# GpSimd splits the first input tile of four units of the first 1x1 convolution

**Profiler page.** One profiled execution on the slowest core, in us unless ns is written; L12 is line 12 of the kernel. 1 busy time (PEld: TensorE's weight loads), 2 busy tenths in 40 slices (PEclk: granted clock), 3 DMA queues, 4 the chain that ended last, 5 costly groups with the idle time before them and its releaser, 6 DMA issues.

```text
span 272.7 us, 4022 instructions
## 1 busy us (share of the span) xinstructions
PE 266.3 (98%) x1485; PEld 249.6 (92%) x1485; DVE 237.9 (87%) x403; ACT 200.9 (74%) x299; POOL 38.3 (14%) x38
## 2 busy tenths in 40 slices
PE   8999999999999999999999999999999999999993
PEld 4788886999999969897999999999999999999992
DVE  1888998999999769699899798998998997979794
ACT  3887976689778669589785856976967939483785
POOL 0000032000000049985002002002002000000010
PEclk9999999999999999999999999999999999999999
DMA  7999925000000010000000000050050050505287
GB/s 252 405 421 418 422 97 202 2 0 2 0 0 1 2 38 0 4 0 0 2 0 0 4 0 0 2 236 0 2 236 0 1 238 0 238 24 212 118 325 267
DMA packets 8019, 28.45 MB, mean 104 GB/s; under 512 B 1088, under 2 KB 4544, under 8 KB 7232
## 3 DMA queue, kind: packets, MB, share of 16 engines
q1 hardware_dynamic: 7712, 27.80, 25.7%
q10 hardware_dynamic: 288, 0.40, 0.4%
HBM read 15.35 MB, written 12.85 MB: 103 GB/s over the span
## 4 chain that ended last, share of the span: by engine, by line
PE 93%; DVE 4%; ACT 2%; issue 0%; ACTq 0%
PE ps L1223 36%; PE ps L1209 21%; PE ps L1212 10%; PE ps L1191 9%; PE ps L1185 5%; PE ps L1170 4%; PE ps L1277 2%; DVE x L1011 2%; PE ps L1271 2%; PE ps L1293 2%; ACT x L675 2%; PE ps L1321 0%; DVE x L1053 0%; DVE x L1073 0%; DVE t2f L1061 0%
## 5 line engine op out<-in xcount | busy, mean ns | idle before, releaser
L608 ACT ACTIVATE x<-x,shift 128x784 f32<-128x784 f32 x32 | 30.0, 947 | 14.2 <-DVE x L1011 14.0
L1011 DVE SCALAR_TENSOR_TENSOR x<-ps,scale,x 128x784 f32<-128x784 f32 x32 | 32.2, 1026 | 0.7 <-PE ps L1212 0.6
L1223 PE MATMUL ps<-vh,wu0h 128*128 128x364 f32 (+1 forms) x96 | 32.3, 336 | 0.1
L1223 PE MATMUL ps<-vh,wu0l 128*128 128x364 f32 (+1 forms) x96 | 32.0, 333 | 0.0
L1223 PE MATMUL ps<-vh,wu1l 128*128 128x364 f32 (+1 forms) x96 | 32.0, 333 | 0.0
L1223 PE MATMUL ps<-vh,wu1h 128*128 128x364 f32 (+1 forms) x96 | 31.9, 333 | 0.0
L1016 DVE TENSOR_TENSOR xl<-x,xh 128x784 fp32r<-128x784 f32 x28 | 26.7, 988 | 6.0 <-ACT xh L615 6.0
L1223 PE MATMUL ps<-vl,wu0h 128*128 128x364 f32 (+1 forms) x96 | 30.8, 334 | 0.0
L1053 DVE SCALAR_TENSOR_TENSOR x<-ps,scal,x 128x784 f32<-128x784 f32 x28 | 28.7, 1024 | 0.1
L763 DVE TENSOR_TENSOR xl<-x,xh 128x392 fp32r<-128x392 f32 x45 | 22.9, 558 | 4.4 <-ACT xh L431 4.4
L431 ACT ACTIVATE xh<-x 128x392 fp32r<-128x392 f32 x45 | 21.2, 523 | 6.5 <-DMA x<-x_dram 5.1
(11 more groups left out here) (226 smaller groups left out, 716.9 us busy)
## 6 DMA issues: line engine op xcount, KB each, us to landing
x<-x_dram SPq DMA_DIRECT2D x12, 784.0 KB, 7.6
out_dram<-x SPq DMA_DIRECT2D x5, 1568.0 KB, 5.1
x<-x_dram SPq DMA_DIRECT2D x14, 196.0 KB, 4.4
out_dram<-x SPq DMA_DIRECT2D x7, 392.0 KB, 3.2
out_dram<-x SPq DMA_DIRECT2D x2, 784.0 KB, 3.6
raw<-w_dram SPq DMA_DIRECT2D x1, 1088.0 KB, 5.1
raw<-w_dram SPq DMA_DIRECT2D x1, 576.0 KB, 8.6
raw<-w_dram SPq DMA_DIRECT2D x2, 256.0 KB, 2.9
```

The costliest lines, as they stand in the source:

```text
L608: nc.scalar.activation(x_quad(q, c), x_quad(q, c), ACT.Relu, bias=shift3[:, c:c + 1]).then_inc(x1_ready, 1)
L1011: nc.vector.scalar_tensor_tensor(x_quad(q, c), ps[:, bank:bank + 2, 0:N], scale3[:, c:c + 1], x_quad(q, c), ALU.mult, ALU.add).then_inc(s_ ...
L1223: return nc.tensor.matmul(by_row(ps[:, bank, 0:N])[:, :, a:RW - b], wu[part][:, TILE[k] + dw, :], by_row(v[:, k, :])[:, :, b:RW - a], star ...
```

**Timings so far.**

- median of three runs: 274.44 us
- the profiled execution: its own time, its span: 274.43 us, 272.7 us
- PE, DVE, ACT, POOL busy: 266.3, 237.9, 200.9, 38.3 us
- 20 to 40 us: PE busy, granted clock: 20.0 us, 1.00
- VectorE low half in the first stage (L763, 392 columns), mean: 558 ns
- VectorE bn_stats of a unit (L768, 392 columns), mean: 561 ns
- VectorE low half in the second block (L1016, 784 columns), mean: 988 ns
- GpSimd low half (L343): 392 columns, 784 columns: 1033 ns, 1916 ns
- GpSimd sums of weights L349, L350, L351: 1022, 1607, 1020 ns

**Task.**

```python
def _L0_conv_ref(x, w1, b1, g1, be1, w2, b2, g2, be2, w3, b3, g3, be3, residual_scale):
    out = jax.nn.relu(_bn(_conv(x, w1, b1, 1, 0), g1, be1))      # 512 -> 128, 1x1
    out = jax.nn.relu(_bn(_conv(out, w2, b2, 1, 1), g2, be2))    # 128 -> 128, 3x3
    out = _bn(_conv(out, w3, b3, 1, 0), g3, be3)                 # 128 -> 512, 1x1
    out = jax.nn.softplus(residual_scale)[0] * out
    return jax.nn.relu(x + out)

def _L1_conv_ref(x, w1, w2, w3, bias1b, bias2a, bias2b, bias3a, bias3b, rscale, rbias):
    out = _conv(x, w1, 'VALID') + bias1b[0]
    out = _conv(out + bias2a[0], w2, 'SAME') + bias2b[0]
    out = _conv(out + bias3a[0], w3, 'VALID') + bias3b[0]
    return jax.nn.relu(out * rscale[0] + rbias[0] + x)
```

**Modification.** For units 8, 10, 12 and 14 GpSimd makes both halves of tile 0: a copy once the tile has landed and the buffer is free, then, after VectorE's three low halves of the unit, the subtraction. TensorE takes tiles 1, 2 and 3 of these units first and tile 0 last, each in three passes. The other units are as before.

```diff
+        FIRST_HALVED = (8, 10, 12, 14)
...
         @block.gpsimd
...
+            for u in FIRST_HALVED:
+                pool.wait_ge(*landed(u))
+                pool.wait_ge(conv1_done, u - XS + 1)
+                high, low = (half[:, 0, :] for half in xs0[u % XS])
+                chain(nc.gpsimd.tensor_copy(high, x[:, u, 0, :]))
+                pool.wait_ge(xtl_ready, halves0(u, CT - 1))
+                split_low(low, x[:, u, 0, :], high).then_inc(first_tile_ready, 1)
             pool.wait_ge(w0u_loaded, 16)
             pool.wait_ge(xtl_ready, halves0(U - 1, CT - 1))
...
-                for i, c in enumerate((1, 0, 3, 2) if u == 0 else (0,)):
-                    pe.wait_ge(*tile_landed(u, c))
-                    last = nc.tensor.matmul(ps[:, bank, 0:N], raw[:, c, :], x[:, u, c, :], start=i == 0, stop=u == 0 and i == CT - 1)
+                if u not in FIRST_HALVED:
+                    for i, c in enumerate((1, 0, 3, 2) if u == 0 else (0,)):
+                        pe.wait_ge(*tile_landed(u, c))
+                        last = nc.tensor.matmul(ps[:, bank, 0:N], raw[:, c, :], x[:, u, c, :], start=i == 0, stop=u == 0 and i == CT - 1)
                 if u > 0:
-                    for c in range(1, CT):
-                        pe.wait_ge(xtl_ready, halves0(u, c))
+                    tiles = (1, 2, 3, 0) if u in FIRST_HALVED else (1, 2, 3)
+                    for c in tiles:
+                        if c == 0:
+                            pe.wait_ge(first_tile_ready, FIRST_HALVED.index(u) + 1)
+                        else:
+                            pe.wait_ge(xtl_ready, halves0(u, c))
                         h, l = xs0[u % XS][0][:, c, :], xs0[u % XS][1][:, c, :]
                         for i, (a, v) in enumerate(((wa0[0], h), (wa0[1], h), (wa0[0], l))):
-                            last = nc.tensor.matmul(ps[:, bank, 0:N], a[:, c, :], v, start=False, stop=c == CT - 1 and i == 2)
+                            last = nc.tensor.matmul(ps[:, bank, 0:N], a[:, c, :], v, start=len(tiles) == CT and c == 1 and i == 0, stop=c == tiles[-1] and i == 2)
```

More of the change, by code:

```diff
@@ L177, in build @@
             sem(n) for n in ("xth_ready", "xtl_ready"))
-        conv1_done, y1_ready, stats_done = (sem(n) for n in ("conv1_done", "y1_ready", "stats_done"))
+        conv1_done, y1_ready, stats_done, first_tile_ready = (sem(n) for n in ("conv1_done", "y1_ready", "stats_done", "first_tile_ready"))
         var_ready, std_ready, recip_ready, bn_ready, mean_ready, eps_added, rest_ready = (
```

**Effect.** Slower: a run takes 1.2% more time than it did.

The change made the kernel slower: 278.06 us median (277.07 to 278.36, six runs) against 274.43 us; ratio 1.0122, 95% interval 1.0110 to 1.0135. The six runs fall into two groups, 277.07 and 277.20 us, and 278.03 to 278.36 us; the profiled execution took 277.07 us, so the trace shows 2.6 of the 3.6 us. What the four longer executions add is taken up with the experiments.

The account below looks back on a forecast made before the run. Conv2's start was taken to hang on GpSimd's chain, not TensorE alone: collisions add 1.5 to 1.8 us, less 0.18 us of slack, so some 1.3 to 1.6 us later; 275.7 us predicted, between 274.3 and 276.6.

Parts of the forecast that it names:

- this path: Before conv2: VectorE finishes unit 15 later, GpSimd's chain and ScalarE's square root follow, conv2 starts 1.3 to 1.6 us later.
- the right side: Whole kernel: slower by over 0.2% was given 0.72, within 0.2% 0.23, faster by over 0.2% 0.05.
- Each collision loses 0.5 to 0.6 us, 1.5 to 1.8 us in all: Behind units 10, 12 and 14, GpSimd's and VectorE's subtractions overlap about 0.6 us, delaying GpSimd's chain 1.5 to 1.8 us.
- Only GpSimd's subtraction was counted: First 1x1 stage: collisions were priced from GpSimd's new subtraction of 392 columns, 1.03 us; its copies were given no cost.
- Only 0.18 us of slack lie between GpSimd's chain and the 3x3 stage: At the square root, which waited only 0.18 us for the variance after the split: that much comes off the delay.
- TensorE, busy from there on, carries the delay to the end unchanged: From conv2's start TensorE is busy nearly without a gap, so the 1.3 to 1.6 us carries to the end.
- TensorE's first stage ends 0.48 us earlier, only to wait: First 1x1 stage: four units with split tiles each about 0.12 us shorter, 0.48 us saved, which ends in the wait.
- The loss behind unit 8 vanishes in a wait for data: VectorE behind unit 8: the collision's loss of some 0.5 to 0.6 us disappears in a wait for data.
- A first stage that is shorter can give little: With GpSimd's chain where it is, only 0.18 us of the 0.48 us saved in the first stage can be had.
- late with unit 15: If VectorE finishes unit 15's last low half later, GpSimd's chain begins later and conv2 starts later.

**Why the prediction was right on the path and wrong on the size.**

**The main cause, as measured.** GpSimd's new instructions and VectorE's low-half subtractions hold each other up. VectorE's three subtractions for a unit took 2.48, 2.47 and 2.16 us instead of 1.50 in units 11, 13 and 15, together 2.6 us; unit 10's data, 0.12 us later in this execution, add the rest. GpSimd's sums of weights, which wait for VectorE's last one, began 2.69 us later, ScalarE's square root behind them 2.35 us later, and the 3x3 stage 2.21 us later. With GpSimd's work alone, and TensorE's part as before, the kernel took 278.31 against 274.68 us, all of the loss; with TensorE's passes alone it took 274.32 us, a gain of 0.36.

**The prediction named this path and the right side**, 275.7 us between 274.3 and 276.6. The time was 278.06 us, 3.6 us above before where 1.3 were forecast, the low end of the 1.3 to 1.6 us of its own sum. Five terms of that sum failed:

- *Each collision loses 0.5 to 0.6 us, 1.5 to 1.8 us in all.* It lost about 0.66 us: with GpSimd's subtractions alone the three units lost 2.0 us together, the 3x3 stage began 1.75 us later, and the kernel took 276.72 us. The overlap had been put at 0.6 us, as if GpSimd began the moment VectorE turned to its bn_stats; it began 0.23 us after that (28.91 against 28.68 us), and the two overlapped for 0.78 us. (The row that the price was taken from shows 0.55 us lost, 1.54 less 0.99, not 0.57.)
- *Only GpSimd's subtraction was counted.* Its copies, which have one input, collide too: units 11 and 13, which meet a subtraction and a copy, took 0.3 us more each than with the subtraction alone, and the forecast put this at nothing. Together with the first point, GpSimd's chain began 2.69 us later instead of 1.8 at most.
- *Only 0.18 us of slack lie between GpSimd's chain and the 3x3 stage.* It was about 0.4 us: the split of the sums came 2.62 us later and the 3x3 stage 2.21. VectorE's first step behind the square root had itself been held by VectorE's own work, so 0.36 us could be gained with the passes alone, where 0.18 were forecast. This miss goes the other way and made the loss smaller.
- *TensorE, busy from there on, carries the delay to the end unchanged.* It did in the profiled execution of 277.07 us, with the clock at full speed between 46 and 60 us. In the one long execution that has a trace, 278.44 us with GpSimd's work alone, the wait itself cost more: TensorE stood idle for 2.69 us, about a microsecond of work later its granted clock fell to 0.50 (1.2 GHz) for some 3.4 us, and 0.94 us more were lost by the last store. With ten more filler matmuls in the wait the clock stayed at 1.00 in the trace and all four runs of the change took 276.88 to 277.74 us. The long runs of the change itself, 278.03 to 278.36 us, have no trace. Three of the four have a mean clock of 0.991 or 0.992, against 0.997 and 0.996 in the two short ones, which fits a stretch of 3.4 us at half speed: an estimate from the traced one gives 0.006 less over 276.6 us. The fourth has 1.000 and is not explained.
- *TensorE's first stage ends 0.48 us earlier, only to wait.* With the passes alone it did end 0.45 us earlier. In the change it ended 0.38 us later than before, since TensorE's weight load waited 0.4 us for GpSimd's low half in units 10, 12 and 14. This cost nothing: the 3x3 stage waited for others.

**What held.** The loss behind unit 8 vanishes in a wait for data: with unit 8 alone changed, VectorE took 2.16 us for unit 9 and the kernel 274.62 against 274.68 us. A first stage that is shorter can give little, as GpSimd's sums set when the square root starts: with the passes alone the square root came right behind the split of the sums, 0.22 us earlier than before. VectorE, which was expected to be late with unit 15, was late with its statistics as well: its aggregation of the variance began 1.73 us later, so by the rows GpSimd's chain added only the last part of the 2.35 us by which the square root was late.

In the trace of the change the instruction that began first kept its pace: GpSimd's subtraction of 28.91 us took its usual 1.03 us, and the one of VectorE that began 0.25 us later paid 0.65 of the 0.78 us in which both ran. A copy of GpSimd that began amid VectorE's subtractions took 0.71 or 0.85 us in place of 0.51; behind the copy of 30.50 us, VectorE's subtraction that was already running kept its 0.55 us, and the next one took 0.87. The Trainium skill, "SBUF — State Buffer", section "Who interferes with whom", says that a VectorE instruction with two inputs in SBUF contends with a GpSimd instruction that reads SBUF, and that the one that starts first blocks the other. The trace agrees with both for the subtraction of 28.91 us and for the copy of 30.50 us.

The Trainium skill, "TensorE: Matmul & The Clock Gate", section "HAM oscillation — how this bites in real kernels", describes waits after which TensorE starts its next work at a reduced clock. The trace of 278.44 us agrees in part: the clock did fall to 0.50 behind a wait of 2.69 us, but the first microsecond of work behind it still ran at 1.00.

**What to carry to other kernels.**

An engine that is nearly idle is not free help: before giving it work, look at what its instructions share with the engine beside it, and at which chain hangs on that engine's last result; here 6.6 us of work on GpSimd cost VectorE 2.6 us on the path to the 3x3 stage. Count every instruction that moves over, the plain copies too, and find where the delayed engine next waits for something else: in front of such a wait a hold-up of 0.66 us cost nothing, behind it it went through to the end. Where a delay leaves TensorE without work, look at the granted clock behind the gap before taking the delay as the whole price.

**What had not been expected of the hardware.**

A copy with one input on GpSimd cost VectorE's two-input subtractions about 0.3 us and itself took 0.71 or 0.85 us in place of 0.51. The granted clock does not behave the same in every execution: behind an idle stretch of 1.93 us it stayed at 1.00 in one traced execution of the change, behind one of 2.69 us it fell to 0.50 with GpSimd's work alone, and with the subtractions alone, where the traced execution idled for 1.62 us, one run of four, at 278.37 us, had a mean clock of 0.991. What decides it was not tried.
